# Four token-tile norms of the last attention row, placed behind the second value copy on VectorE

**Profile.** The page is one execution under the profiler, slowest core; times in us unless marked ns, Lnnn a source line. Parts: engine busy times, 40 slices in busy tenths (PEclk is TensorE's granted clock), DMA queues, the critical chain, the costliest instruction groups (busy, mean ns, idle before and its releaser), DMA issues.

```text
span 727.6 us, 14813 instructions
## 1 busy us (share of the span) xinstructions
PE 676.9 (93%) x5475; PEld 528.3 (73%) x5475; DVE 527.6 (73%) x1160; ACT 375.5 (52%) x559; POOL 173.1 (24%) x220
## 2 busy tenths in 40 slices
PE   4899999998989999999999999999999999989990
PEld 3799999997778888888888655554554554668870
DVE  5786767676676666666767688789789888875655
ACT  3634443333422233223223699999899999424550
POOL 4572727130010000000002030005105405343551
PEclk9999999999999999999999999999999999999995
DMA  7557475722718887788775399977979640654535
GB/s 256 185 165 276 167 266 171 284 79 65 249 47 295 286 300 249 250 280 292 164 224 114 65 140 203 169 129 115 223 114 193 116 60 2 235 210 138 161 124 195
DMA packets 57115, 131.99 MB, mean 181 GB/s; under 512 B 10292, under 2 KB 36788, under 8 KB 53596
## 3 DMA queue, kind: packets, MB, share of 16 engines
q1 hardware_dynamic: 53692, 123.65, 62.6%
q0 software_dynamic: 2256, 6.18, 2.4%
q10 hardware_dynamic: 1104, 1.31, 0.6%
HBM read 79.09 MB, written 48.82 MB: 176 GB/s over the span
## 4 chain that ended last, share of the span: by engine, by line
PE 73%; DVE 10%; POOL 6%; ACT 3%; DMA 3%; issue 3%; SPq 0%; ACTq 0%; DVEq 0%; POOLq 0%
PE ps L740 15%; PE ps L742 15%; PE ps L741 14%; PE ps L1084 10%; PE ps L1044 7%; PE ps L1272 4%; DVE p L2049 2%; PE ps L1288 2%; PE ps L826 1%; DMA prob<-in_ctxT 1%; ACT p L1522 1%; POOL nv L398 1%; POOL na L401 1%; PE ps L1256 1%; PE ps L1106 1%
## 5 line engine op out<-in xcount | busy, mean ns | idle before, releaser
L1522 ACT ACTIVATE p<-ps 128x1024 f32<-128x1024 f32 (+1 forms) x208 | 192.6, 1053 | 9.0 <-PE ps L1044 8.9
L2049 DVE TENSOR_SCALAR p<-p 128x1024 f32<-128x1024 f32 (+1 forms) x208 | 138.9, 687 | 19.0 <-ACT p L1522 18.4
L1084 PE MATMUL ps<-p,vsl 128*17 128x256 f32 (+1 forms) x1664 | 116.0, 386 | 5.0 <-DVE p L2049 4.6
L1434 ACT ACTIVATE hh<-h 128x512 fp32r<-128x512 f32 x50 | 31.6, 632 | 130.3 <-DVE h L1911 113.2
L1044 PEld LDWEIGHTS ps<-qst,kst 49*128 49x128 f32 (+1 forms) x832 | 57.3, 183 | 48.5 <-issue 23.4
L398 POOL TENSOR_SCALAR nv<-mv 128x2 f32<-128x2 f32 (+1 forms) x8 | 9.0, 1127 | 340.1 <-DVE mv L2005 197.4
L1044 PE MATMUL ps<-qst,kst 49*128 49x256 f32 (+1 forms) x832 | 82.0, 312 | 1.8 <-ACT p L1522 1.1
L740 PE MATMUL ps<-xTh,w_hi 128*128 128x512 f32 x200 | 79.9, 400 | 1.5 <-DVE h L1907 0.8
L742 PE MATMUL ps<-xTh,w_lo 128*128 128x512 f32 x200 | 79.2, 396 | 0.0
L741 PE MATMUL ps<-xTl,w_hi 128*128 128x512 f32 x200 | 78.8, 394 | 0.0
L1084 PEld LDWEIGHTS ps<-p,vsl 128*17 128x17 f32 (+1 forms) x1664 | 35.8, 97 | 44.8 <-DVE p L2049 12.0
(11 more groups left out here) (302 smaller groups left out, 1527.2 us busy)
## 6 DMA issues: line engine op xcount, KB each, us to landing
x_slots<-blank SPq DMA_DIRECT2D x20, 1032.0 KB, 6.0
kst<-k_hi SPq DMA_DIRECT2D x64, 200.2 KB
w_raw<-in_w SPq DMA_DIRECT2D x25, 384.0 KB, 3.7
v_one<-vst SPq DMA_DIRECT2D x4, 1768.0 KB, 8.0
kst<-k_lo SPq DMA_DIRECT2D x32, 200.2 KB
e_w<-in_w SPq DMA_DIRECT2D x2, 3072.0 KB, 17.0
vsl<-v_one SPq DMA_DIRECT2D x3, 1768.0 KB, 15.6
k_hi<-kh SPq DMA_DIRECT2D x24, 200.0 KB, 2.3
```

The lines of the kernel that those rows point to most:

```text
L1084: mm = pe.matmul(ps[32 * j:32 * j + VW, 6 + job % 2, 0:SEQ], vsl[0:rows, b % 2, at_:at_ + VW], p32[0:rows, x % PBUF, (2 * t + c) * SEQ:(2 ...
L1434: act.activation(hh[:, half, :], h32[:, half, :], ACT.Copy).then_inc(hh_rdy, 1)
L1522: act.activation(p32[0:rows, x % PBUF, :], psf[0:rows, bank * 512:bank * 512 + 1024], ACT.Exp, scale=0.25).then_inc(p_exp, 1)
L2049: dve.tensor_scalar(t, t, CLO, CHI, ALU.max, ALU.min).then_inc(p_clip, 1)
```

**Starting point.**

| what | value |
|---|---|
| median of 3 runs | 731.97 us (728.75 to 734.04) |
| the profiled execution's own time | 729.51 us |
| its span in the profile | 727.6 us |
| mean granted clock of TensorE | 0.979 |
| TensorE busy | 676.9 us, 93% |
| VectorE busy | 527.6 us, 73% |
| ScalarE busy | 375.5 us, 52% |
| GpSimd busy | 173.1 us, 24% |
| share of the chain of work that ended last: TensorE | 73% |
| the same: VectorE | 10% |

**Computes.**

```python
def attn0(n, ctx, mask):              # per batch: n 256x256, ctx 1601x256
    s = n @ ctx.T / 16
    p = softmax(where(mask, s, -1e30))
    return where(any(mask), p @ ctx, 0)

def layernorm(x):
    return (x - mean(x)) / sqrt(var(x) + 1e-5)

x = x + attn0(layernorm(x), ctx, mask)
x = x + experts0(layernorm(x))        # gate from the same norm
k, v = ctx @ Wk.T + bk, ctx @ Wv.T + bv   # for the second attention
```

**Modification.** In the last row, the norms of token tiles 2 to 5 are issued by VectorE behind the copies of the first and second value unit and the low part of the last probability tile, where they stood in front of all three. Nothing else is changed.

```diff
                     next_rstd(0, NT - 2, 1)
                     next_rows(0, 2)
                 ptl(i, 2)
-                if last:
-                    next_rows(2, NT - 2)
                 if i == 0:
                     norm_rstd(2, NT, 1)
                     norm_rows(2, 4, 1)
...
                 vev(b, h)
                 ptl(i, 3)
                 vev(b, h + 1)
+                if last:
+                    next_rows(2, NT - 2)
                 row_sum(i)
                 for n in range(h + 2, h + 4):
                     vev(b, n)
```

**After the run.** New time over old: 0.9967, so close to no change.

The changed kernel took 727.89 us in the median of 20 executions (725.39 to 730.18); the kernel before took 730.5 us in 20 executions (726.35 to 734.04). The ratio is 0.9967 with a 95% interval of 0.9951 to 0.9983: 2.4 us less, between 1.2 and 3.6 us. The profiled execution took 728.1 us, its span is 726.3 us and its mean granted clock 0.977.

The account below looks back on a forecast made before the run. VectorE was taken to bound the kernel for a moment, its norms delaying the copy TensorE awaits. Gains of 1.2 (wait) + 1.1 (clock) - 0.1 (new waiting) = 2.2 us gave 729.9 us, range 727.6 to 732.3.

Parts of the forecast that it names:

- What bounds the place: Before the last value unit: TensorE needs the PSUM bank freed by the first value copy, queued on VectorE behind four norms.
- the term of the wait: At the last value unit: with the four norms moved, TensorE resumes near 170.0, 1.2 to 1.3 us earlier.
- New waiting: At the transposes after the last value unit: waiting for the later norms costs about 0.1 us.
- The clock: Behind the hole, in value unit and twelve transposes: clock mostly holds instead of 0.50, gaining 0.4 + 0.7 = 1.1 us.
- The rest moves along: Behind the transposes: everything, the weight transfer included, hangs on the readout and moves along with it.
- The way to the slower side: Clock falls all the same and again at the hole before the last transposes: minus 1.2, plus about 1.6, 732.4 us.

**Why the prediction was right, and in which term it was off.**

The prediction was 729.9 us, 2.1 us under the 731.97 us of before; measured were 727.89 us against 730.5 us, 2.4 us less (interval 1.2 to 3.6). The main cause of the measured outcome is the shorter wait of TensorE in front of the last value unit. VectorE did four norms first and only then the copy that frees the PSUM bank; with the copy first, the hole in TensorE's work shrank from 1.89 to 0.61 us, and the unit starts 1.28 us sooner. Compared at equal mean clock the change is worth 1.30 us, plus or minus 0.49; what is left of the 2.4 us is not assigned, since a gain by the clock is not shown.

The time itself was met in part by luck. The 731.97 us it started from was the median of three executions, 1.5 us above that of 20, and 727.89 us lies 2.0 us under the forecast, 0.3 us from the lower end of its range of 727.6 to 732.3 us. The sum of the terms was 2.2 us (1.2 for the wait, 1.1 for the clock, less 0.1 of new waiting).

**What bounds the place, and the term of the wait: right.** The prediction said that the last value unit waits for the first value copy, that the copy stands behind four norms of 1.37 us, and that moving them lets TensorE start 1.2 to 1.3 us sooner. It read TensorE's restart at 171.27 us as falling into the copy; by the rows the copy ends at 170.53 + 0.68 = 171.21 us, just ahead of it, which changes nothing in the sum. Measured against a mark ahead of the hole, the unit starts 1.28 us sooner in each of two profiles of the change. With two of the norms moved the hole was 1.26 us, with none in front 0.61 us, with the four computed twice in front 3.31 us. With the four put back in front and also left behind the copies, the hole was 1.89 us again, the unit started as late as before, and at equal mean clock the kernel took 1.03 us more than the changed one, plus or minus 0.77. Its plain ratio to the kernel before, 0.9997 (0.9966 to 1.0028), is too wide to tell. Over all executions, compared at equal mean clock, the change is worth 1.30 us, plus or minus 0.49 (late norms included).

**New waiting: mis-sized.** The prediction took 0.1 us for transposes that wait for the late norms. It was 0.30 us: the twelve transposes behind the value unit take 1.77 us with all four norms late, and 1.47 us with only two late. The wait alone is thus worth 0.97 us, not 1.2 - 0.1 = 1.1 us.

**The clock: it held at this place, but the 1.1 us booked for it are not shown in the time.** The prediction booked 1.1 us because the clock, 0.50 for some 3.4 us behind the hole of the profile before, would hold with the shorter one: 0.4 us in the value unit and 0.7 us in the transposes. It did hold at that place in both profiles of the change. In the profile with the hole filled by spare matmuls, where it held and no norm was late, the value unit took 0.77 us for 1.17 us, the 0.4 us forecast, and the transposes 1.47 us for 2.68 us, 1.2 us and not 0.7. But the prediction counted the fall as one that every execution of the kernel before has, and gave the next hole, 1.88 us long in both kernels, no share in the sum. The runs showed three things in place of that. First, the same 1.89 us hole lowered the clock in two profiles of the kernel before (the readout behind the transposes starts 1.61 us later for it) and not in the profile with the norms computed twice. Second, where the first hole lowered nothing, the second did so in two of five profiles, and this cost 1.36 us; one of these was a profile of the changed kernel. Third, over 32 executions of the change and 68 of the kernel before, the mean clock is higher by 0.0016, plus or minus 0.0018. The time falls by 477 us per unit of mean clock over all executions, which makes this 0.8 us, plus or minus 0.9. So the forecast 1.1 us were 1.61 us at this place in the profile it was read from, and 0.8 us in the mean with an interval that holds zero. That a hole of TensorE lowers the mean clock at all is shown by the two extremes: with the hole filled by 15 spare matmuls it rose by 0.0039 (plus or minus 0.0026), with the hole lengthened to 3.31 us it fell by 0.0027 (plus or minus 0.0017). That the change itself raises it is not shown: with the norms computed twice, and the hole 1.89 us long, the mean clock was as much above that of the kernel before (0.0015, plus or minus 0.0030). The Trainium skill, "TensorE: Matmul & The Clock Gate", Part 1, says that the gate watches activity in a free-running window that does not start with the kernel, so that its switching points differ from run to run. The profiles fit this: behind the same 1.88 us hole the changed kernel had a clock of 1.00 in one profile and of 0.53 in the first microsecond in the other.

**The rest moves along: right for the stage.** The prediction said that everything behind hangs on the readout. From a mark ahead of the hole, the start of ScalarE's last small copy, to the transposes of the gate's weights the change took 40.56 us against 43.15 us, 2.59 us less, of which 2.58 us (6.88 - 4.30) were there when the readout started. The profiled spans differ by only 1.3 us because in that one execution of the changed kernel the clock was low in 409 to 417 and 511 to 515, where it had been less so before; a second profile of the changed kernel had neither, and low stretches elsewhere, and a kernel with all norms in front had both.

**The way to the slower side** (732.4 us) was the clock falling at this hole and at the next, the second fall priced at 1.6 us. A fall at the second hole cost 1.36 us. No profile had both falls; eight profiles are too few to give its share.

**What to carry to other kernels.**

When an in-order engine both frees buffers for the bottleneck engine and does work that is wanted only later, put the freeing copy first, as soon as its input is there; what it is worth is read from the idle time in brackets at the waiting instruction. Set what the late work then costs against it: with two norms late nothing waited, with four late the transposes waited 0.30 us, and moving all four still gained more at this place (0.97 us against 0.62 us). And do not count a fall of the clock seen in one profile as a cost of every execution: look at several, or compare the mean clocks of many executions beside the times.

**What the runs showed of the hardware.**

- A TensorE hole of 1.89 us was followed by a clock of 0.50 (1.2 GHz of 2.4 GHz) in two profiles and by 1.00 in a third; at the later hole of 1.88 us it fell in two of eight. The one of 3.31 us was followed by 0.50 in its one profile, those of 0.61 us and 1.26 us by 1.00 in three of three. Each fall cost 1.4 to 1.6 us.
- In all eight profiles the clock also fell near 625 us and near 710 us, far behind the change, and near 412 us in six of eight.
- Executions of one kernel spread by nearly 10 us (725.75 to 735.41 us over 35 of the kernel before), and the mean granted clock accounts for most of it: the standard deviation of 2.6 us of these 35 goes down to 1.3 us about the fitted line. The Trainium skill, "TensorE: Matmul & The Clock Gate", Part 1, states that this gate was measured at two settings only, half and full rate; this case agrees: the whole windows inside a fall read 0.50 and those outside 1.00 in all eight profiles.
